# Edge attention: ScalarE's copies in places of their own, k scaled in its copy, the first norm's squares and products tile by tile on ScalarE

### What does this kernel compute?

```python
def reference(x, weight, alphas, k, v, a_edges, W_gat, att_src, att_dst, b_gat, gamma, beta, W1, b1, W2, b2, g_edges):
    x = x + conv3x3(group_norm(x, 32 groups), weight mixed with its circulant blocks)
    t = to_tokens(x)                                   # 32 images x 256 pixels = 8192 tokens of 64
    t = t + attention(layer_norm(t), k, v, a_edges)    # 80000 edges among 5000 nodes
    t = t + experts(layer_norm(t), ..., g_edges)       # graph gate over 262144 edges, top 2 of 4 experts
    return from_tokens(t)

def attention(q, k, v, edge_index):                    # 8 heads of 8
    src, dst = edge_index
    score = exp(clip(sum(k[src] * q[dst], -1) / sqrt(8), -5, 5))
    wV = segment_sum(v[src] * score, dst)
    Z = segment_sum(score, dst)
    return wV / (Z + 1e-6)

def layer_norm(t):
    return (t - mean(t)) / sqrt(var(t) + 1e-5)
```

### What does the change do?

In the first norm VectorE computes the negated mean; ScalarE makes the squares with their sums (64 tiles, one operation each) and later the scaled result (64 more), and VectorE makes the variance and the factor at two new places of the order, between steps of the second sort. ScalarE's `lay` of the attention is split into four pieces with places of their own: `lay` (q), `go` (the flags of runs), `keys` (k, now multiplied by 8 ** -0.5 in the copy) and `values` (v). They are issued around the sum of the chunk before. `rows`, too, has a place of its own. The scale leaves VectorE's clamp of the scores, which becomes one operation in place of two. Both halves of the one-hots for the join are made after the last sum.

```diff
@@ -205,7 +205,8 @@
 
 COST = {"stage": lambda *_: 2.8, "toggle": lambda *_: 1.3, "enter": lambda *_: 2.6, "group": lambda g, cross: 1.4 * cross + 0.7}
 FIRST_CHUNK, SORT_EACH, LAY_TAKES, WEIGH_TAKES = 60.0, 22.0, 9.0, 1.0
-FOUND_WAITS = (30.0, 14.0, 6.0)
+FOUND_WAITS, NORM_WAITS = (30.0, 14.0, 6.0), (12.0, 5.0)
+FLIPS_FIRST = 8.0
 
 
 def interleaved():
@@ -222,19 +223,34 @@
             order.append(("sorted", None))
         return us
 
+    for part, us in zip(("variance", "scale"), NORM_WAITS):
+        sort_for(us)
+        order.append((part, None))
     for part, us in enumerate(FOUND_WAITS):
         sort_for(us)
         order.append(("count", part))
     order.append(("ends", None))
     left = sort_for(FIRST_CHUNK)
+    order += [(part, 0) for part in ("lay", "go", "keys", "values")]
     for chunk in range(A_CHUNKS):
-        order.append(("lay", chunk))
-        rest = left + SORT_EACH - LAY_TAKES - WEIGH_TAKES + sort_for(LAY_TAKES)
+        more = chunk + 1 < A_CHUNKS
         order.append(("score", chunk))
-        rest += sort_for(WEIGH_TAKES)
+        if more:
+            order.append(("lay", chunk + 1))
+        left += SORT_EACH - WEIGH_TAKES + sort_for(WEIGH_TAKES)
+        if more and not steps:
+            order.append(("keys", chunk + 1))
         order.append(("sum", chunk))
-        left = sort_for(rest) if rest > 0 else rest
-    assert not steps and order.index(("sorted", None)) < order.index(("lay", A_CHUNKS - 1))
+        if more and steps:
+            order += [("go", chunk + 1), ("rows", chunk)]
+            left += sort_for(FLIPS_FIRST) - FLIPS_FIRST
+            order += [("keys", chunk + 1), ("values", chunk + 1)]
+        elif more:
+            order += [("go", chunk + 1), ("values", chunk + 1), ("rows", chunk)]
+        else:
+            order.append(("rows", chunk))
+        left = sort_for(left) if left > 0 else left
+    assert not steps and order.index(("sorted", None)) < order.index(("score", A_CHUNKS - 1))
     return order + [("join", None)]
 
 
@@ -524,6 +540,7 @@
                              "ends_set", "starts_done", "pos_set"))
         found = [[sem(f"found{k}_{n}") for n in range((3, 4)[k])] for k in range(2)]
         head_set, head_shifted, q_first_in = sem("head_set"), sem("head_shifted"), sem("q_first_in")
+        mean_set, squares_set, scale_set = sem("mean_set"), sem("squares_set"), sem("scale_set")
         root_in, root_out, y_set, q_out, q_scattered = (sem(n) for n in ("root_in", "root_out", "y_set", "q_out", "q_scattered"))
         far_set, far_scattered, far_found, far_ends_in = (sem(n) for n in ("far_set", "far_scattered", "far_found", "far_ends_in"))
         a_end_in = [sem(f"a_end_in{n}") for n in range(len(A_PIECES))]
@@ -1153,19 +1170,39 @@
                 if k >= FLIP_FROM:
                     tokens(k - FLIP_FROM)
             tokens(HALF // 2 - 1)
+            act.wait_ge(mean_set, 1)
+            for i in range(NT):
+                last = nc.scalar.activation(y_tok[:, i, :], t_tok[:, i, :], ACT.Square, bias=ln_sum[:, i:i + 1], accum_out=ln_var[:, i:i + 1])
+            last.then_inc(squares_set, 1)
             act.wait_ge(root_in, 1)
             nc.scalar.activation(ln_var, ln_var, ACT.Sqrt).then_inc(root_out, 1)
+            act.wait_ge(scale_set, 1)
+            for i in range(NT):
+                last = nc.scalar.activation(y_tok[:, i, :], t_tok[:, i, :], ACT.Identity, bias=ln_sum[:, i:i + 1], scale=ln_var[:, i:i + 1])
+            last.then_inc(y_set, 1)
 
             def lay(c):
 
-                b = c % 2
-                act.wait_ge(a_seed_in[b], c // 2 * 16 + 16)
+                act.wait_ge(a_seed_in[c % 2], c // 2 * 16 + 16)
                 act.wait_ge(a_flags, c + 1)
                 by_f = q_fm.rearrange("p (f j) -> p f j", j=A_RUN)
-                nc.scalar.copy(by_f[:, :, 1:], q_seed[b].rearrange("p j f -> p f j")[:, :, 1:])
-                nc.scalar.copy(a_go.rearrange("p (f j) -> p f j", j=A_RUN), bc(a_nst[:, None, :], [P, HALF_F, A_RUN]))
+                nc.scalar.copy(by_f[:, :, 1:], q_seed[c % 2].rearrange("p j f -> p f j")[:, :, 1:])
+
+            def go(c):
+
+                if c >= 1:
+                    act.wait_ge(a_summed, c)
+                nc.scalar.copy(a_go.rearrange("p (f j) -> p f j", j=A_RUN), bc(a_nst[:, None, :], [P, HALF_F, A_RUN])).then_inc(a_laid, 1)
+
+            def keys(c):
+
+                b = c % 2
                 act.wait_ge(kv_in[b], (c // 2 + 1) * 16 * A_RUN)
-                nc.scalar.copy(a_prod.rearrange("p (f j) -> p f j", j=A_RUN), kv[b][:, :, 0:CH].rearrange("p j f -> p f j")).then_inc(a_laid, 1)
+                nc.scalar.mul(a_prod.rearrange("p (f j) -> p f j", j=A_RUN), kv[b][:, :, 0:CH].rearrange("p j f -> p f j"), A_DIM ** -0.5).then_inc(a_laid, 1)
+
+            def values(c):
+
+                b = c % 2
                 nc.scalar.copy(a_msg[:, 0:CH * A_RUN].rearrange("p (f j) -> p f j", j=A_RUN), kv[b][:, :, CH:].rearrange("p j f -> p f j")).then_inc(a_used, 1)
 
             def weigh(c):
@@ -1190,8 +1227,8 @@
             for what, arg in SORT_AND_ATTEND:
                 if what == "step":
                     sort_flips([arg], g_key, G_BANKS)
-                elif what not in ("sorted", "count", "ends"):
-                    {"lay": lay, "score": weigh, "sum": rows, "join": join}[what](arg)
+                elif what not in ("sorted", "count", "ends", "sum", "variance", "scale"):
+                    {"lay": lay, "go": go, "keys": keys, "values": values, "score": weigh, "rows": rows, "join": join}[what](arg)
 
             for n in range(8):
                 for k, (lo, hi) in enumerate(A_PIECES):
@@ -1733,9 +1770,24 @@
             n_far = dve.value_load(far_count[0:1, 0:1], min_val=0, max_val=P * A_W)
 
             dve.wait_ge(t_taken, HALF // 2)
-            layer_norm(1, 1e-5, square_a, 0, NT)
+            step(V.tensor_reduce(ln_sum, t_tok, AX_X, ALU.add))
+            step(ts(ln_sum, ln_sum, -1.0 / CH, ALU.mult))
+            dve.sem_inc(mean_set, 1)
             dve.wait_ge(g_edges_in, 32)
             pack(g_key, G_W, TOKENS)
+
+            def first_variance():
+
+                dve.wait_ge(squares_set, 1)
+                step(ts(ln_var, ln_var, 1.0 / CH, ALU.mult, 1e-5, ALU.add))
+                dve.sem_inc(root_in, 1)
+
+            def first_scale():
+
+                dve.wait_ge(root_out, 1)
+                step(V.reciprocal(ln_var, ln_var))
+                step(tt(ln_sum, ln_sum, ln_var, ALU.mult))
+                dve.sem_inc(scale_set, 1)
 
             def a_count(part):
 
@@ -1758,7 +1810,7 @@
                     V.scalar_tensor_tensor(at_head, q_carry, chunk_cont[:, c:c + 1], q_seed[c % 2][:, 0, :], ALU.mult, ALU.add).then_inc(a_flags, 1)
 
             def score(c):
-                dve.wait_ge(a_laid, c + 1)
+                dve.wait_ge(a_laid, 2 * c + 2)
                 for half in range(2):
                     at = slice(half * HALF_F * A_RUN, (half + 1) * HALF_F * A_RUN)
                     step(V.tensor_tensor_scan(q_edge, a_go, q_fm[:, at], 0.0, ALU.mult, ALU.add))
@@ -1767,8 +1819,7 @@
                     step(tt(a_prod[:, at], q_edge, a_prod[:, at], ALU.mult))
                 step(V.tensor_reduce(a_score.rearrange("p (h j) -> p h j", j=A_RUN),
                                      a_prod.rearrange("p (h d j) -> p h j d", d=A_DIM, j=A_RUN), AX_X, ALU.add))
-                step(ts(a_score, a_score, A_DIM ** -0.5, ALU.mult, -5.0, ALU.max))
-                ts(a_score, a_score, 5.0, ALU.min).then_inc(a_scored, 1)
+                ts(a_score, a_score, -5.0, ALU.max, 5.0, ALU.min).then_inc(a_scored, 1)
 
             def weighted_sum(c):
                 dve.wait_ge(a_used, c + 1)
@@ -1791,7 +1842,6 @@
 
             def join_one_hots(half):
 
-                dve.wait_ge(a_used, A_CHUNKS - 1 + half)
                 for lo in range(half * NT // 2, (half + 1) * NT // 2, 16):
                     ins = tt(join_hot[:, lo:lo + 16], bc(join_at[:, lo:lo + 16, None], [P, 16, P]), bc(iota[:, None, :], [P, 16, P]), ALU.is_equal)
                 step(ins)
@@ -1799,9 +1849,9 @@
             def join():
 
                 step(V.tensor_copy(a_tails, a_sum.rearrange("p (f j) -> p f j", j=A_RUN)[:, :, A_RUN - 1]))
-                dve.sem_inc(join_set, 1)
-                join_one_hots(1)
-                dve.sem_inc(join_set, 1)
+                for half in range(2):
+                    join_one_hots(half)
+                    dve.sem_inc(join_set, 1)
 
             step(V.memset(a_nst[:, 0:1], 0.0))
             for what, arg in SORT_AND_ATTEND:
@@ -1813,13 +1863,17 @@
                     search_rows(g_key[G_LAST], g_nodes, 2)
                 elif what == "join":
                     join()
+                elif what in ("go", "keys", "values", "rows"):
+                    pass
+                elif what == "variance":
+                    first_variance()
+                elif what == "scale":
+                    first_scale()
```

(2 more changed lines are left out.)

### What did one profiled run look like?

The page is one execution under the profiler, slowest core; times in us unless marked ns, Lnnn a source line. Parts: engine busy times, 40 slices in busy tenths (PEclk is TensorE's granted clock), DMA queues, the critical chain, the costliest instruction groups (busy, mean ns, idle before and its releaser), DMA issues.

```text
span 2460.4 us, 34130 instructions
## 1 busy us (share of the span) xinstructions
PE 1174.3 (48%) x12527; PEld 992.9 (40%) x12527; DVE 1910.5 (78%) x3399; ACT 678.3 (28%) x678; POOL 1621.2 (66%) x1631
## 2 busy tenths in 40 slices
PE   4662000011001001000234895899899899899486
PEld 2231000011001001000233553598899898899366
DVE  8888998987987998998666102289999999989456
ACT  2010004353343444544311112122222222222221
POOL 0004777777777777777575777777777777777370
PEclk9776555555555555555555555599999999999558
DMA  9501313333332332334217153122222222221101
GB/s 337 218 1 37 80 32 118 105 106 104 106 93 92 105 105 86 119 106 137 73 39 83 31 183 44 9 31 27 39 30 27 40 30 27 40 30 23 32 10 35
DMA packets 121991, 182.45 MB, mean 74 GB/s; under 512 B 62704, under 2 KB 81330, under 8 KB 115314
## 3 DMA queue, kind: packets, MB, share of 16 engines
q1 hardware_dynamic: 69650, 118.82, 14.9%
q0 software_dynamic: 52192, 61.51, 14.0%
HBM read 94.33 MB, written 85.92 MB: 73 GB/s over the span
## 4 chain that ended last, share of the span: by engine, by line
DVE 60%; POOL 13%; issue 9%; PE 9%; ACT 5%; DMA 2%; DVEq 1%; POOLq 0%; SPq 0%; ACTq 0%
DVE arena L1336 29%; DVE arena L1339 11%; POOL arena L729 9%; DVE arena L1995 4%; DVE psum L1764 4%; DVE arena L1788 4%; DVE arena L1768 3%; PE psum L1028 2%; POOL d_adseed L805 2%; DVE arena L1944 2%; PE psum L989 2%; PE psum L1001 2%; POOL d_qseed L751 2%; ACT arena L1165 1%; ACT arena L1168 1%
## 5 line engine op out<-in xcount | busy, mean ns | idle before, releaser
L1336 DVE TENSOR_TENSOR arena<-arena 128x512 f32<-128x512 f32 (+12 forms) x1526 | 788.9, 561 | 163.3 <-ACT arena L1145 65.6
L729 POOL DMA_INDIRECT arena<-in_kv,arena x640 | 641.2, 1002 | 408.1 <-DVEq L1728 200.4
L729 POOL DMA_INDIRECT arena<-d_h,arena x668 | 643.6, 964 | 203.5 <-issue 203.5
L1028 PE MATMUL psum<-arena 128*128 128x128 bf16 x10080 | 601.1, 222 | 26.5 <-DVE arena L1339 17.7
L1028 PEld LDWEIGHTS psum<-arena 128*128 128x128 bf16 x10080 | 589.6, 99 | 31.1 <-issue 26.7
L838 PE MATMUL psum<-arena 128*128 128x128 f32 (+1 forms) x362 | 84.2, 400 | 833.6 <-DVEq L1425 757.9
L838 PEld LDWEIGHTS psum<-arena 128*128 128x128 f32 (+1 forms) x362 | 64.3, 207 | 854.6 <-DVEq L1425 773.4
L1339 DVE TENSOR_SCALAR arena<-arena 128x512 bf16<-128x512 f16 (+9 forms) x1065 | 334.7, 375 | 35.2 <-DVE arena L1995 11.0
L1336 DVE TENSOR_TENSOR arena<-psum,arena 128x512 f32<-128x512 f32 (+2 forms) x179 | 141.5, 798 | 215.8 <-PE psum L989 202.4
L989 PEld LDWEIGHTS psum<-arena 128*128 128x128 f32 x512 | 113.7, 328 | 146.8 <-issue 110.1
L989 PE MATMUL psum<-arena 128*128 128x64 f32 x512 | 125.1, 427 | 54.9 <-ACT arena L1250 38.3
(11 more groups left out here) (194 smaller groups left out, 1441.7 us busy)
## 6 DMA issues: line engine op xcount, KB each, us to landing
d_gs<-arena SPq DMA_DIRECT2D x32, 768.0 KB, 3.5
d_as<-arena SPq DMA_DIRECT2D x20, 1152.0 KB, 4.5
d_qseed<-arena SPq DMA_DIRECT2D x5, 4096.0 KB, 31.4
arena<-d_qseed SPq DMA_DIRECT2D x20, 1024.0 KB, 5.0
arena<-d_h,arena POOLq DMA_INDIRECT x668
arena<-in_kv,arena POOLq DMA_INDIRECT x640, 2.6
d_adseed<-arena SPq DMA_DIRECT2D x1, 4096.0 KB, 29.3
arena<-in_w_blocks SPq DMA_DIRECT2D x1, 2304.0 KB, 21.4
```

Of the source, the lines that this page charges most:

```text
L729: return pool.indirect_dma_start(out, None, table, bass.IndirectOffsetOnAxis(index[:, t:t + 1], 0))
L1028: last = nc.tensor.matmul(ps[2 + turn_of(b, m)][:, k * PICK_W:(k + 1) * PICK_W], pick_hot[m // 2 % 2][t][:, (m % 2 * BATCH + k) * P:(m % 2 ...
L1336: return V.tensor_tensor(o, a_, b_, op)
```

### What were the times without the change?

| what | before |
|---|---|
| median of 3 runs | 2462.86 us |
| profiled execution, time / span | 2462.15 us / 2460.4 us |
| VectorE busy | 1910.5 us (78%) |
| GpSimd busy | 1621.2 us (66%) |
| TensorE busy | 1174.3 us (48%) |
| ScalarE busy | 678.3 us (28%) |
| first norm's first reduction on VectorE starts | 219.0 us |
| first scatter of q on GpSimd starts | 323.68 us |
| copies of v on ScalarE (line 1169) | 20, of 3.7 us each |

### What was expected?

GpSimd was taken to pace the kernel where the change acts; its waits of 14.8 and 16.7 us should go, 31.5 us, less 1.5 us for remnants and a few us for one-hots: 2434 us, range 2426 to 2452.

### Did it help?

The kernel now needs 1.4% less time.

The changed kernel took 2426.35 us (median; 2421.65 to 2428.82, 4 runs) against 2462.84 us before: a ratio of 0.9855, 95% interval 0.9842 to 0.9867, or 36.5 us less. Run again later beside the kernel before, it gave 0.9865 (0.9850 to 0.9880), 2428.34 us. So the gain is 33 to 36.5 us.

A forecast was written before the change was run, and what follows sets the result against it.

The forecast's parts named there:

- The mechanism forecast: Attention chunks: k/v buffers come free earlier and the last chunk starts sooner, so GpSimd's 14.8 and 16.7 us waits go.
- the gain lasts to the end: Behind the attention: end gathers, second search and TensorE's experts start from this path, so the gain stays, less a few us.
- 31.5 us forecast, less 1.5: GpSimd's waits in the attention's chunks: 14.8 plus 16.7 us should go, with 1.5 us taken off for remnants.
- remnants of the waits: GpSimd's two waits in the attention's chunks: 1.5 us taken off the 31.5 us sum for what might remain.
- The first norm gains nothing by itself: First norm: y was ready at about 245 us, the first scatter ran only at 323 us, so no gain of its own.
- The few us for the one-hots moved behind the last sum: Join's one-hots, now behind the last sum: a few us taken off the gain that lasts to the end.
- The way to slower: Sort: flips behind copies waiting for gathers stall VectorE 126 us instead of 75, last sum late, 2490 us; slower 0.04.

### Why was the prediction right, and where its reasons were not?

**The main cause.** The forecast was 2434 us (2426 to 2452), the measured time 2426.35 us: at the lower edge of the range, 0.35 us inside it, and 2428.34 us when measured again. The mechanism forecast is the one found, but the gain forecast is 4 to 8 us short. The kernel got faster because GpSimd no longer waits in the attention's chunks. Before, it waited 14.8 us for ScalarE to copy v and so free a buffer, and 16.7 us for the last chunk's rows to reach DRAM. Both waits are zero in the changed kernel, and with them 31.5 us go. The forecast that the gain lasts to the end held: from the first gather of the attention's rows to the end, before took 1236.5 us and after 1236.0 us.

**GpSimd's waits as what to price the change by: right for the new places, too narrow for the work.** In the kernel before VectorE is busy 78% of the time and GpSimd 66%. The Trainium skill (Perfetto Trace Analysis, "Identifying the Most-Contended Engine") would have the engine of the highest occupancy optimized first. By the work taken off VectorE (about 25 us) that gives 2438 us; by GpSimd's waits it is 2431. The runs agree with each for a part. With all of that work off VectorE and ScalarE's copies in their old places the kernel took 2434.7 us, so VectorE's work counted in full there. What the busy share does not tell is the other half: with the new places of ScalarE's copies alone, and none of that work taken off, the kernel took 2427.3 us. With 18 memsets of GpSimd added to the changed kernel it took 2448.0 us, some 21 us more for 21.3 us of work.

**The size: 31.5 us forecast, less 1.5, against 33 to 36.5 measured.** No remnants of the waits were left to take off. Between the two profiled executions, 35.8 us apart, the sum is: 31.5 us of waits, 4.5 us of shorter k/v gathers (640 of them took 636.7 us instead of 641.2), 1.6 us of an earlier start and 0.5 us at the end, less 2.4 us given back in the list gathers that run while the last chunk is computed. The shorter gathers came again in a second pair of profiles (637.7 and 640.7 us); the earlier start did not (0.2 us). Why gathers get shorter or longer stays open: over all kernels of this case the 640 took between 632.8 and 644.9 us. The forecast had no term for them. With 0.4 us more gained the time would have left the range, so that the range held is in part luck.

**"The first norm gains nothing by itself": wrong as it stood.** The forecast looked only at when the norm's result is ready (245 us before, 271 us after, needed at 320 us), and there it is right. But with the norm alone moved to ScalarE the kernel took 2442.3 us, 20 us less: GpSimd waited 4.2 us for v and 6.5 us for the rows, where it had waited 14.8 and 16.7. So the norm's passes had held up VectorE's sort, and through it the chunks and the release of the buffers. The two halves of the change remove the same waits: the new places alone are worth 34.5 us, norm and scale alone 27 us, both 33 to 36.5 us. So in the forecast's sum the norm stood rightly at about nothing, but for another reason than the one given: the new places had already won what it wins.

**Which of the places does it: the copies of k and v.** In the kernel with the new places alone (2427.3 us), only these were moved back to right before each score. It then took 2453.3 us, and GpSimd's waits were back at 15.3 us for v and 16.0 us for the last rows.

**VectorE's slack: much smaller than I thought.** About as much work as the change took off, 24.4 us, put into the scores of the changed kernel cost 21 us. VectorE then came so late with chunk 17 that GpSimd waited 7.8 us for the sorted list, whose store stands behind that chunk's rows in SyncE's order, and 4.3 us for v. With the list stored first, the kernel took 2441.7 us instead of 2447.3. So GpSimd's gathers and VectorE's work are nearly level after the change. Where VectorE's work lies matters too: some 25 us of it in the first norm and the clamps, with the new places, cost nothing.

**The few us for the one-hots moved behind the last sum: not there.** With half of them put back before the last score the kernel took 2431.4 us, no less. VectorE waits some 32 us behind the last sum for the gathers of the attention's rows, which leaves room for the one-hots (4.5 us for half of them).

**The way to slower: it did not come.** The fear was that ScalarE's copies of flipped keys, which VectorE's sort needs, would stand behind k/v copies that wait for gathers, 2490 us in all. VectorE's waits for flipped keys fell instead, from 51.6 to 33.9 us. The new list puts some 8 us of the sort ahead of the k/v copies, which may be why; no run leaves that out.

### What carries over to other kernels?

An engine that feeds others with gathers in fixed order is priced by its waits, not by its busy share: when its other pauses are a fixed gap between operations, its remaining waits are about the gain to be had from everybody else (here 31.5 of 33 to 36.5 us). But such a wait can be removed from more than one side, by copying out earlier or by less work on the engine that comes last. Two changes that remove the same wait do not add up, so test each alone before crediting either. When all the waits of one engine are gone, look at once at how far behind the next engine stands, and at stores that wait behind others in one queue: here 5 to 9 us of slack stood between no loss and a new wait.

### What did the runs show of the hardware?

Two things I had not expected. First, four stores of small pieces (12147 packets for 0.72 MB) raised the median landing time of the gathers beside them to 8.4 us. With the stores moved elsewhere, the gathers in the same 25 us landed in 2.5 us, and the kernel took 6.8 us less. Second, summing the squares of a 64-column tile on ScalarE comes as two instructions (busy us, mean ns of one):

```profile
L1181 ACT ACTIVATE arena<-arena 128x64 f32<-128x64 f32 x64 | 21.3, 428 | 5.8 <-DVEq L1790 5.8
L1175 ACT ACTIVATE arena<-arena 128x64 f32<-128x64 f32 x64 | 21.2, 332 | 4.8 <-DVEq L1775 4.8
L1175 ACT ACTIVATION_READ_ACCUMULATOR arena<-arena 128x1 f32 x64 | 11.9, 186 | 0.0
```

The norm costs ScalarE 54 us in all, three times the 18 us that it saves VectorE. It did no harm here, since ScalarE had only one more small operation to do there.
